# Two graph layers on 8 cores: first degrees from chunk 0's blocks, phases of four tiles, natural rows in ScalarE's DMA queue

## The chip, the cores and the metric

The kernel runs on the 8 cores of one Trainium2 chip. The cores do not exchange data: each computes 512 of the 4096 output rows and repeats the whole first layer for itself. The time is device microseconds of the slowest core, median over runs. The profile is one execution, read on its slowest core (core 7).

## The reference

Input is x (4096 x 256) and a dense 4096 x 4096 matrix adj, in float32. Cut to what matters here, the first layer is

```
deg  = jnp.sum(adj_matrix, axis=1)
dinv = (deg + 1.0) ** (-0.5)
aug  = dinv[:, None] * (adj_matrix + jnp.eye(n)) * dinv[None, :]
L0   = jax.nn.relu(aug @ x @ weight)
x    = _layernorm(x + L0)
```

The second layer uses adj three times for the core's own 512 rows: as adj @ x behind two sigmoid gates, as the mask of an attention whose scores are s_left[i] + s_right[j], and as adj @ (x @ W_gcnb). A residual and a layer norm follow. What the change touches is the first layer: a node tile can be used as a matmul operand only when its row sum (its degree) is known, since it is scaled by dinv first.

## The kernel before

A tile is 128 nodes (32 tiles), a chunk is 512 rows of adj (8 chunks, RT = 4 tiles each). Y = x @ weight is made first, per tile, in `y_batch`. The first layer then runs in **phases** (`PHASES`, eleven of them): eight phases of two source tiles, two of four and a last one of eight (24 to 31), in which the second layer is interleaved. In a phase every chunk i of rows gets one unit "L": a block of adj, transposed on the host so that source nodes lie on partitions, is loaded by DMA into one of six places of `raw` (512 KB a place), split by ScalarE into `part_hi` (`high`) and by VectorE into `part_lo` (`low`), and multiplied on TensorE against the phase's stationary tiles `sta_hi` and `sta_lo` (`unit`: 2 halves x tiles x 3 products of 128x512, so 12 matmuls for two tiles). The result of a chunk in a phase stays in two PSUM banks until VectorE adds it into `agg` (`keep`: two operations for each chunk and phase). Four tiles to a unit make units of two places.

The stationary tiles of phase k need the degrees of its tiles. The degree of a tile comes from two sides. The part of its rows right of the tiles done so far is loaded as natural rows, in pieces of 1024 columns (`row_pieces`, four buffers), which ScalarE sums along the row (`row_sum`). The part left of it is in blocks that already came by: GpSimd adds those up over the phases in `deg_left` (`left_sum`), and TensorE turns the sum into a column with one-column matmuls (`left_degrees`). VectorE adds both (`degrees`), GpSimd takes the power -0.5 (`roots`), ScalarE scales the tile (`stationary_high`), VectorE makes the rest (`stationary_low`), and TensorE waits for that at the start of each phase. For phase 0 there is no left part: all 4096 columns of two tiles come as eight pieces ahead of everything else. For tiles 0 to 3 all columns come as pieces.

Order: `plan` lists the units. `phase_steps` spreads the pieces for phase k+1 over the units of phase k, and SyncE issues blocks and pieces from that one list, in one DMA queue: a piece waits until its buffer is summed, a block until its place is free (`load_block` waits for `low` and, for summed blocks, for GpSimd). Each engine runs its part of the list in order.

## Time and profile before

| | us |
|---|---|
| median of three runs (lowest, highest) | 577.44 (577.25, 578.67) |
| the profiled execution | 576.86 |
| its span, core 7 | 575.0 |
| TensorE busy | 502.9 (87%) |
| VectorE busy | 450.5 (78%) |
| ScalarE busy | 329.0 (57%) |
| GpSimd busy | 282.8 (49%) |
| DMA queue of SyncE | 124.21 MB, 68.3% of 16 engines' span |

The shares are means over stages that differ: a stretch in which the first degrees are gathered, the two-tile phases, the four-tile phases and the last phase. The table of stretches below keeps them apart. A DMA share near 1 means that all 16 DMA engines had packets all the time; the GB/s beside it tell what that brought.

### The profile page before, as it was taken

The page shows a single profiled execution, that of the slowest core. Times are in us where ns is not written, and L with a number is a line of the kernel's source. Part 1 is how long each engine was busy: PE and PEld are TensorE (multiplying, and loading weights), DVE is VectorE, ACT ScalarE, POOL GpSimd, SP SyncE. Part 2 cuts the span into 40 slices and gives each one's busy share as a digit, 9 for nine tenths or more (in the row PEclk, how much of TensorE's full clock was granted, in tenths as well). Part 3 has the DMA queues.
Part 4 walks back from the last instruction along what each step waited for, and adds up shares of the span by engine and source line. Part 5 has one row for each costly group of instructions (what it writes and reads, how often), then busy time and mean ns, then how long its engine had stood idle before and what let it go on. Part 6 is the DMA issues. An engine that isn't in the chain of part 4 may idle for free.

```text
span 575.0 us, 6695 instructions; the slowest of 8 cores (570.7 to 575.0 us)
## 1 busy us (share of the span) xinstructions
PE 502.9 (87%) x2282; PEld 412.6 (72%) x2282; DVE 450.5 (78%) x627; ACT 329.0 (57%) x443; POOL 282.8 (49%) x214
## 2 busy tenths in 40 slices
PE   5169787889898989979999999999899998989894
PEld 4147665667687877858888888888688777867683
DVE  3136979797889999898676577569999998898835
ACT  4655756564846749464564366256777394856601
POOL 0114989899999978295253410035340725417001
PEclk9778999999999999999999999999999999999798
DMA  8999996999899999977699487974253372320000
GB/s 217 244 299 334 278 308 174 324 311 318 228 332 261 299 310 271 326 236 253 221 248 338 104 304 258 319 268 156 74 220 134 123 246 79 141 74 1 0 2 36
DMA packets 30530, 124.64 MB, mean 217 GB/s; under 512 B 4000, under 2 KB 5536, under 8 KB 24864
## 3 DMA queue, kind: packets, MB, share of 16 engines
q1 hardware_dynamic: 30496, 124.21, 68.3%
q8 instruction: 18, 0.29, 0.2%
q14 instruction: 16, 0.13, 0.1%
HBM read 123.67 MB, written 0.52 MB: 216 GB/s over the span
## 4 chain that ended last, share of the span: by engine, by line
PE 30%; POOLq 22%; issue 19%; DVE 10%; POOL 9%; DMA 5%; ACT 4%; DVEq 1%; SPq 0%; ACTq 0%
PE bank_a L489 13%; PE bank_l L489 13%; POOLq L984 11%; POOLq L982 9%; POOL deg_left L997 5%; DVE part_lo L591 4%; DMA pieces<-in_rows 4%; DVE agg L605 2%; DVE sta_lo L631 2%; PE bank_e L517 2%; DMA raw<-in_blocks 1%; POOL dinv L989 1%; ACT part_hi L858 1%; PE bank_e L489 1%; ACT pieces L900 1%
## 5 line engine op out<-in xcount | busy, mean ns | idle before, releaser
L591 DVE TENSOR_TENSOR part_lo<-raw,part_hi 128x1024 fp32r<-128x1024 f32 (+1 forms) x104 | 184.4, 1773 | 55.3 <-ACT part_hi L858 54.7
L858 ACT ACTIVATE part_hi<-raw 128x1024 fp32r<-128x1024 f32 (+1 forms) x104 | 143.6, 1387 | 113.5 <-POOL raw L967 31.1
L980 POOL TENSOR_TENSOR deg_left<-deg_left,raw 128x512 f32<-128x512 f32 (+1 forms) x100 | 176.9, 1769 | 20.7 <-DMA raw<-in_blocks 7.0
L489 PE MATMUL bank_l<-part_hi,sta_hi 128*128 128x512 f32 x288 | 116.2, 404 | 26.2 <-ACT sta_hi L865 12.5
L489 PE MATMUL bank_a<-part_hi,sta_hi 128*128 128x512 f32 x272 | 108.3, 398 | 26.6 <-DVE agg L605 17.1
L489 PE MATMUL bank_l<-part_hi,sta_lo 128*128 128x512 f32 x288 | 114.0, 397 | 0.0
L489 PE MATMUL bank_l<-part_lo,sta_hi 128*128 128x512 f32 x288 | 114.0, 396 | 0.0
L489 PE MATMUL bank_a<-part_lo,sta_hi 128*128 128x512 f32 x272 | 106.6, 392 | 0.0
L489 PE MATMUL bank_a<-part_hi,sta_lo 128*128 128x512 f32 x272 | 106.5, 392 | 0.0
L843 ACT ACTIVATE pieces<-pieces 128x1024 f32<-128x1024 f32 (+3 forms) x80 | 77.7, 971 | 32.3 <-DMA pieces<-in_rows 31.6
L997 POOL TENSOR_TENSOR deg_left<-deg_left,nodes 128x256 f32<-128x256 f32 x32 | 35.8, 1149 | 101.5 <-ACT deg_left L882 101.5
L489 PEld LDWEIGHTS bank_l<-part_hi,sta_hi 128*128 128x128 f32 x288 | 55.0, 191 | 40.8 <-DVE part_lo L591 13.0
L489 PEld LDWEIGHTS bank_a<-part_hi,sta_hi 128*128 128x128 f32 x272 | 51.6, 190 | 42.9 <-issue 25.7
L489 PEld LDWEIGHTS bank_l<-part_hi,sta_lo 128*128 128x128 f32 x288 | 55.1, 191 | 12.2 <-DVE sta_lo L631 0.3
L489 PEld LDWEIGHTS bank_l<-part_lo,sta_hi 128*128 128x128 f32 x288 | 55.1, 192 | 11.4 <-DVE part_lo L591 0.6
L605 DVE TENSOR_TENSOR agg<-bank_l,agg 128x512 f32<-128x512 f32 x84 | 54.4, 682 | 9.2 <-PE bank_l L489 8.0
L489 PEld LDWEIGHTS bank_a<-part_hi,sta_lo 128*128 128x128 f32 x272 | 51.5, 189 | 11.0
L489 PEld LDWEIGHTS bank_a<-part_lo,sta_hi 128*128 128x128 f32 x272 | 51.6, 190 | 10.3
L605 DVE TENSOR_TENSOR agg<-bank_a,agg 128x512 f32<-128x512 f32 x74 | 47.9, 680 | 3.2 <-PE bank_a L489 3.2
L989 POOL TENSOR_TENSOR dinv<-degp,half 128x2 f32<-128x2 f32 (+2 forms) x11 | 14.8, 1344 | 70.7 <-DVE degp L624 43.9
L489 PE MATMUL bank_e<-part_hi,sta_hi 128*128 128x512 f32 x80 | 33.0, 413 | 4.1 <-DVE part_lo L591 4.1
L631 DVE SCALAR_TENSOR_TENSOR sta_lo<-nodes,dinv,sta_hi 128x256 fp32r<-128x256 f32 x32 | 31.3, 1031 | 4.0 <-ACT sta_hi L865 4.0
(114 smaller groups left out, 598.3 us busy)
## 6 DMA issues: line engine op xcount, KB each, us to landing
pieces<-in_rows SPq DMA_DIRECT2D x66, 512.0 KB, 9.8
raw<-in_blocks SPq DMA_DIRECT2D x64, 512.0 KB, 9.7
raw<-in_blocks SPq DMA_DIRECT2D x32, 1024.0 KB, 7.2
raw<-in_own SPq DMA_DIRECT2D x8, 1024.0 KB, 5.1
pieces<-in_rows SPq DMA_DIRECT2D x8, 256.0 KB, 8.9
nodes<-in_xt SPq DMA_DIRECT2D x4, 512.0 KB, 8.7
nodes<-in_x SPq DMA_DIRECT2D x2, 1024.0 KB, 9.0
nodes<-in_x SPq DMA_DIRECT2D x1, 2048.0 KB, 15.5
```

The costliest lines, as they stand in the source:

```text
L489: ins = pe.matmul(banks[h][:], sta[:, s, h * P:(h + 1) * P], mov[:, cols], start=first and n == 0, stop=last and n == len(order) - 1)
L517: ins = pe.matmul(banks_of(u)[j // 2][:, (j % 2) * D:(j % 2 + 1) * D], sta[:, at], mov[:, h, :], start=h == 0 and m == 0, stop=h == H - 1 ...
L591: dve.tensor_tensor(part(part_lo, u), source(u), part(part_hi, u).bitcast(F32), ALU.subtract).then_inc(lo_ready, 1)
L605: dve.tensor_tensor(agg[:, u.i, h, :], banks[h][:], agg[:, u.i, h, :], ALU.add).then_inc(kept[h], 1)
L631: ins = dve.scalar_tensor_tensor(out=sta_lo[:, t % STA, :], in0=nodes[:, t, :], scalar=dinv[:, t:t + 1], in1=sta_hi[:, t % STA, :].bitcast ...
L843: act.activation(piece, piece, ACT.Copy, accum_out=deg_parts[:, st, w:w + 1]).then_inc(row_done, 1)
L858: act.activation(part(part_hi, u), source(u), ACT.Copy).then_inc(hi_ready, 1)
L980: ins = pool.tensor_tensor(to, p, q, ALU.add)
L982: pool.drain()
L984: pool.drain()
L989: pool.tensor_tensor(dinv[:, a:b], degp1[:, a:b], half[:, 0:b - a], ALU.pow).then_inc(dinv_ready, 1)
L997: pool.tensor_tensor(val[:, r, :], val[:, r, :], nodes[:, RT * c + r, :], ALU.add).then_inc(added, 1)
```

## The change

- The phases are (0,4), (4,8), (8,12), (12,16), (16,20), (20,24), (24,32): seven for eleven. Units stay two tiles wide in all but the last phase, so a chunk of a phase has two units and one result.
- Chunk 0's row of blocks (tiles 0 to 31, 16 loads of 512 KB, `START_SUMS`) is loaded first. Ten of the sixteen are summed on TensorE by one-column matmuls (`start_degrees`), six are added up by VectorE (`start_add`) and then summed on TensorE (`start_degrees_of_dve`). That gives the degrees of tiles 0 to 3. The blocks of tiles 4 to 23 stay in SBUF (in `nodes` and in `sta_hi`/`sta_lo` space, `stay`) until their phase uses them; those of tiles 24 to 31 are loaded again in the last phase.
- Chunk 0 is now the first chunk of a phase. In phases 0 and 1 the chunk k+1 is not added up by GpSimd but by TensorE, with a matrix of ones (`chunk_sum`), and ScalarE keeps that row (`keep_chunk_row`).
- Pieces of natural rows are needed for tiles 4 to 31 only. ScalarE issues them in its own DMA queue, four ahead of the one it sums (`load_rows`); SyncE's queue holds blocks and x only.

```
-PHASES = [(0, 2), (2, 4), (4, 6), (6, 8), (8, 10), (10, 12), (12, 14), (14, 16), (16, 20), (20, 24), (24, 32)]
+PHASES = [(0, 4), (4, 8), (8, 12), (12, 16), (16, 20), (20, 24), (24, 32)]
...
-    return i >= FIRST_SUMMED and k < phase_of(RT * i + RT - 1)
+    return i >= FIRST_SUMMED and k < phase_of(RT * i + RT - 1) and not row_summed(k, i)
+def row_summed(k, i):
+    return k < ROW_SUMMED and i == k + 1
...
+    step = RT if k == LAST else 2
+    return [(t, t + step) for t in range(a, b, step)]
...
-    first = a * P if a >= FIRST_SUMMED * RT else 0
+    first = a * P
+    if k == 0:
+        return []
...
-EARLY_Y = 4
+EARLY_Y = 2
+ROW_SUMMED = 2
...
+        self.stays = RT <= tiles[0] < 24
+        self.by_dve = n in (1, 3, 6, 8, 10, 12)
+START_SUMS = [Sum(n, (t, t + 2)) for n, t in enumerate([24, 26, 28, 30, 0, 2] + list(range(4, 24, 2)))]
...
             load_xt(-1)
-            for r in row_pieces(0):
-                load_row(r)
+            sp.dma_start(eye_sb[:], eye).then_inc(eye_in, 16)
+            for s in START_SUMS:
+                load_start(s)
...
+            def chunk_sum(u):
+                for t in range(u.count):
+                    for m, mov in enumerate((part(part_hi, u), part(part_lo, u))):
+                        ins = pe.matmul(bank_t[1][:], ones_r[:], mov[:, t * CHUNK:(t + 1) * CHUNK],
...
+            def start_degrees(s):
+                raw_loaded(pe, s)
+                block = source(s)
+                for t in range(s.count):
+                    for r in range(RT):
+                        ins = pe.matmul((bank_l + bank_a)[r][:, 0:1], block[:, t * CHUNK + r * P:t * CHUNK + (r + 1) * P], ones[:, 0:1],
...
+            def start_add(s, first):
+                raw_loaded(dve, s)
+                dve.tensor_tensor(start_sum, source(first) if s.done == 2 else start_sum, source(s), ALU.add)...
...
+            def load_row(n):
+                st, _, c0, c1 = ROWS[n]
+                if n >= PIECES:
+                    act.wait_ge(row_done, n - PIECES + 1)
+                act.dma_start(pieces[:, n % PIECES, 0:c1 - c0], rows[st * P:(st + 1) * P, c0:c1]).then_inc(row_in[n % PIECES], 16)
...
             def row_sum(r):
+                load_rows(n + PIECES)
                 act.wait_ge(row_in[n % PIECES], 16 * (n // PIECES + 1))
```

SyncE's queue from its first instruction on, before (in_w is the weight, in_xt the transposed x, in_rows natural rows, in_blocks the transposed blocks):

```order
L400 DMA nodes<-in_w 128x512
L378 DMA nodes<-in_xt 128x512
L378 DMA nodes<-in_xt 128x1536
L371 DMA pieces<-in_rows 128x1024 x8
L398 DMA raw<-in_blocks 128x1024
L408 DMA eye_sb<-in_eye 128x128
L371 DMA pieces<-in_rows 128x1024 x2
L398 DMA raw<-in_blocks 128x1024
```

The same place after the change:

```order
L469 DMA agg<-in_w 128x512
L435 DMA nodes<-in_xt 128x1024 x2
L471 DMA eye_sb<-in_eye 128x128
L467 DMA raw<-in_blocks 128x1024 x6
L465 DMA nodes<-in_blocks 128x1024 x6
L465 DMA stay<-in_blocks 128x1024 x4
L457 DMA raw<-in_blocks 128x1024 x20
L435 DMA nodes<-in_xt 128x1024
```

Sixteen loads of blocks stand where eight pieces stood, and no piece stands among the blocks any more.

ScalarE from the Y tiles to the first units of phase 0, before (L843 sums a piece, L858 makes part_hi, L865 scales a tile):

```order
L858 ACTIVATE part_hi<-nodes 128x512 x4
L843 ACTIVATE pieces,deg_parts<-pieces 128x1024 x8
L858 ACTIVATE part_hi<-raw 128x1024
L865 ACTIVATE sta_hi<-nodes,dinv 128x256 x2
L843 ACTIVATE pieces,deg_parts<-pieces 128x1024 x2
L858 ACTIVATE part_hi<-raw 128x1024
```

and after (L1017, L1024 and L1002 are the same three steps, L985 issues a piece):

```order
L1017 ACTIVATE part_hi<-nodes 128x1024 x2
L1017 ACTIVATE part_hi<-raw 128x1024 x2
L1024 ACTIVATE sta_hi<-nodes,dinv 128x256 x4
L985 DMA pieces<-in_rows 128x1024 x3
L985 DMA pieces<-in_rows 128x512
L1002 ACTIVATE pieces,deg_parts<-pieces 128x1024
L985 DMA pieces<-in_rows 128x1024
L1002 ACTIVATE pieces,deg_parts<-pieces 128x1024
L985 DMA pieces<-in_rows 128x1024
L1002 ACTIVATE pieces,deg_parts<-pieces 128x1024
L1017 ACTIVATE part_hi<-raw 128x1024
```

The two units of chunk 0 are split before the first scaling, the first pieces are issued after it, and three pieces are summed ahead of the third unit's `high`.

## Rows read from the trace of the kernel before

**Rows 1.** Stretches by stage: us, busy of PE, PEld, DVE, ACT, POOL, then clock, DMA share, GB/s.

```profile
0.00:29.00 29.00, 9.34 (x49) 8.87 (x49) 7.37 (x15) 15.13 (x25) 2.15 (x6) 0.86 0.90 231
29.00:62.00 33.00, 25.44 (x84) 18.49 (x84) 19.57 (x23) 20.40 (x29) 12.94 (x11) 0.81 0.99 313
91.00:120.00 29.00, 23.77 (x100) 18.15 (x100) 25.34 (x27) 20.32 (x32) 25.39 (x17) 1.00 0.87 258
29.00:261.00 232.00, 200.37 (x881) 161.01 (x882) 198.49 (x239) 140.66 (x212) 180.62 (x118) 0.97 0.92 285
261.00:360.00 99.00, 98.59 (x481) 83.33 (x480) 69.26 (x68) 53.53 (x63) 32.27 (x22) 1.00 0.76 252
360.00:575.00 215.00, 194.64 (x876) 159.33 (x874) 175.42 (x307) 119.64 (x143) 67.78 (x68) 0.97 0.36 125
```

**Rows 2.** The chain that ended last, in order of time: start us, us, what.

```profile
224.41 1.74 PE bank_t L542 x8
...
261.10 5.44 PE bank_l L489 x24
...
339.24 1.68 PE bank_t L501 x16
340.91 2.99 PE bank_e L517 x24
...
360.25 10.88 PE bank_l L489 x48
```

**Rows 3.** The page's costliest groups, three of them: busy us, mean ns, idle before.

```profile
L591 DVE TENSOR_TENSOR part_lo<-raw,part_hi 128x1024 fp32r<-128x1024 f32 (+1 forms) x104 | 184.4, 1773 | 55.3 <-ACT part_hi L858 54.7
L980 POOL TENSOR_TENSOR deg_left<-deg_left,raw 128x512 f32<-128x512 f32 (+1 forms) x100 | 176.9, 1769 | 20.7 <-DMA raw<-in_blocks 7.0
...
L605 DVE TENSOR_TENSOR agg<-bank_l,agg 128x512 f32<-128x512 f32 x84 | 54.4, 682 | 9.2 <-PE bank_l L489 8.0
```

**Rows 4.** Stretches of 10 us, columns as in the first group.

```profile
0.00:10.00 10.00, 2.93 (x12) 2.63 (x12) 2.38 (x8) 3.79 (x6) 0.19 (x4) 1.00 0.75 176
10.00:20.00 10.00, 6.37 (x36) 6.16 (x36) 3.88 (x6) 6.05 (x11) 0.00 (x0) 1.00 0.97 283
...
90.00:100.00 10.00, 7.99 (x33) 6.03 (x34) 9.47 (x11) 7.63 (x13) 9.10 (x8) 1.00 0.57 142
...
140.00:150.00 10.00, 6.25 (x27) 4.62 (x26) 7.53 (x9) 6.63 (x9) 9.10 (x9) 1.00 0.72 232
```

**Rows 5.** Waits of SyncE's DMA queue: us in total, times, longest.

```profile
SPq L388 <- DVE part_lo L591: 196.3, 34, 15.3
```

**Rows 6.** Timeline of the start: start us, us, engine, line, operation, tile.

```profile
13.42 0.33 PEld L517 LDWEIGHTS bank_t<-w_lo,part_hi 128*128 128x128 f32 x1
...
13.63 0.41 PE L517 MATMUL bank_t<-w_lo,part_hi 128*128 128x256 f32 x1
...
13.84 0.41 PE L517 MATMUL bank_t<-w_hi,part_lo 128*128 128x256 f32 x1
...
16.14 0.28 PE L517 MATMUL bank_t<-w_hi,part_lo 128*128 128x256 f32 x1
...
25.04 1.06 ACT L843 ACTIVATE pieces<-pieces 128x1024 f32<-128x1024 f32 x1 [1.75 <-DMA pieces<-in_rows]
...
28.95 1.19 PE L489 MATMUL bank_l<-part_hi,sta_hi 128*128 128x512 f32 x2 [12.54 <-ACT sta_hi L865]
```

**Rows 7.** The page's DMA issues: KB each, median us from issue to landing.

```profile
pieces<-in_rows SPq DMA_DIRECT2D x66, 512.0 KB, 9.8
```

**Rows 8.** Timelines of GpSimd, ScalarE and VectorE around 245 us: degrees to stationary tiles.

```profile
244.37 1.02 POOL L989 TENSOR_TENSOR dinv<-degp,half 128x4 f32<-128x4 f32 x1 [7.91 <-DVE degp L624]
...
246.21 1.70 ACT L865 ACTIVATE sta_hi<-nodes,dinv 128x256 fp32r<-128x256 f32 x4
...
249.99 5.78 DVE L631 SCALAR_TENSOR_TENSOR sta_lo<-nodes,dinv,sta_hi 128x256 fp32r<-128x256 f32 x4
```

More of the change, by code:

```diff
@@ L101, with __init__ @@
 LAST_BANKS = "lale" + "l" * (CHUNKS - 4)
+class Sum:
+    def __init__(self, n, tiles):
+        self.kind, self.n, self.tiles, self.count = "S", n, tiles, 2
+        self.width = 2 * CHUNK
+        self.stays = RT <= tiles[0] < 24
+        self.place = None if self.stays else 4 + tiles[0] // 2 if tiles[0] < RT else (tiles[0] - 24) // 2
+        self.by_dve = n in (1, 3, 6, 8, 10, 12)
+START_SUMS = [Sum(n, (t, t + 2)) for n, t in enumerate([24, 26, 28, 30, 0, 2] + list(range(4, 24, 2)))]
+STAYS = [s.tiles[0] for s in START_SUMS if s.stays]
+for _s in START_SUMS:
+    _s.done = sum(o.by_dve == _s.by_dve for o in START_SUMS[:_s.n + 1])
 class Unit:
@@ L115, in __init__ @@
         self.summed = kind == "L" and summed(k, i)
+        self.row_summed = kind == "L" and row_summed(k, i)
+        self.stays = kind == "L" and i == 0 and RT <= self.tiles[0] < 24
 def plan():
@@ L139, in plan @@
     held = {}
-    place = result = diagonals = sums = 0
-    loads, holders = [0] * RAW, [None] * RAW
+    place = 4
+    result = diagonals = sums = 0
+    loads, holders = [1] * place + [0] * (RAW - place), START_SUMS[0:place] + [None] * (RAW - place)
     part_place, part_holders = 0, [None] * PARTS
@@ L152, in plan @@
         part_place += places
-        if u.kind in "LA":
+        if u.kind in "LA" and not u.stays:
             place += place % places
@@ L156, in plan @@
             mine = slice(u.place, u.place + places)
-            u.before = [old for old in holders[mine] if old]
+            u.before = [old for old in holders[mine] if old and old.kind != "S"]
+            u.start_sums = [old for old in holders[mine] if old and old.kind == "S"]
+            if len(u.before) and u.before[0].kind == "L" and u.before[0].k == 0 and u.before[0].i == 0:
+                u.start_sums = [s for s in START_SUMS if s.tiles == u.before[0].tiles]
             holders[mine] = [u] * places
@@ L206, in phase_steps @@
     steps, done = [], 0
-    room = len(units) - AHEAD
+    start = ROWS_AFTER if k == 0 else 0
+    room = len(units) - AHEAD - start
     for j, u in enumerate(units):
         steps.append(("unit", u))
-        upto = min(len(rows), -(-len(rows) * (j + 1) // room))
+        upto = min(len(rows), max(0, -(-len(rows) * (j + 1 - start) // room)))
         steps += [("row", r) for r in rows[done:upto]]
@@ L238, in two_layers @@
         nodes = sb("nodes", [P, TILES, D])
+        with nc.sbuf_tensor("stay", [P, 2 * STA, D], F32) as stay:
+            pass
         sta_hi = sb("sta_hi", [P, STA, D], F32R)
@@ L339, in raw_loaded, with stays_at @@
         def raw_loaded(eng, u):
-            eng.wait_ge(raw_in[u.place], 16 * u.load)
+            if u.stays:
+                eng.wait_ge(stays_in[STAYS.index(u.tiles[0])], 16)
+            elif u.kind == "S":
+                eng.wait_ge(raw_in[u.place], 16)
+            else:
+                eng.wait_ge(raw_in[u.place], 16 * u.load)
+        def stays_at(tile):
+            if tile < 16:
+                return nodes[:, 2 * tile:2 * tile + 4, :].rearrange("p s d -> p (s d)")
+            s = 8 + 2 * (tile - 16) + (STA // 2 if tile >= 20 else 0)
+            return stay[:, s:s + 4, :].rearrange("p s d -> p (s d)")
         def source(u):
+            if u.kind in "LS" and u.stays:
+                return stays_at(u.tiles[0])
             if u.kind == "Y":
@@ L398, in load_block, with load_start @@
                 sp.dma_start(raw_block(u), src).then_inc(raw_in[u.place], 16)
+            def load_start(s):
+                u = next(u for u in UNITS if u.kind == "L" and u.i == 0 and u.tiles[0] <= s.tiles[0] < u.tiles[1])
+                block = blocks[BLOCK_AT[u.n]:BLOCK_AT[u.n] + P * u.count * CHUNK].rearrange("(p n) -> p n", p=P)
+                at = (s.tiles[0] - u.tiles[0]) * CHUNK
+                src = block[:, at:at + s.width]
+                if s.stays:
+                    sp.dma_start(source(s), src).then_inc(stays_in[STAYS.index(s.tiles[0])], 16)
+                else:
+                    sp.dma_start(raw_block(s), src).then_inc(raw_in[s.place], 16)
             sp.dma_start(w0_sb, w0).then_inc(w0_in, 16)
[L401 removed]
             load_xt(-1)
[L403 to L404 removed]
+            sp.dma_start(eye_sb[:], eye).then_inc(eye_in, 16)
+            for s in START_SUMS:
+                load_start(s)
             for k in range(LAST + 1):
                 for n, (what, step) in enumerate(phase_steps(k)):
[L407 to L409 removed]
+                    if what == "unit" and step.n == START[k] + XT_AT:
                         load_xt(k)
[L411 to L413 removed]
+                    if what == "unit" and step.kind in "LA" and not step.stays and not (k == 0 and step.i == 0):
                         load_block(step)
@@ L505, in y_batch, with start_degrees_of_dve @@
+            def start_degrees_of_dve():
+                pe.wait_ge(dve_summed, sum(s.by_dve for s in START_SUMS))
+                for t in range(2):
+                    for r in range(RT):
+                        pe.matmul((bank_l + bank_a)[r][:, 0:1], start_sum[:, t * CHUNK + r * P:t * CHUNK + (r + 1) * P], ones[:, 0:1],
+                                  start=False, stop=False)
             def y_batch(u):
```

166 lines of the change are left out of this document (116 added, 50 removed).

## The prediction

> **What bounds the kernel now.** I read the stretches by stage first, then the chain, then the costliest groups, and the start last.
>
> The stretches cut the span into four parts [rows 1]. Up to 29 us the first degrees are gathered and TensorE (PE) is busy 9.3 us. From 29 to 261 us the eight two-tile phases run, 29.0 us each: PE 200 of 232 us, VectorE (DVE) 198, GpSimd (POOL) 181, and the DMA engines at a share of 0.92 with 285 GB/s. From 261 to 360 us the two four-tile phases: PE 98.6 of 99 us, all else well below. The last phase takes 215 us and the change leaves its work as it is. Its start is where the chain has 48 matmuls of one bank in a row [rows 2].
>
> So the four-tile phases are bound by PE and can't get shorter, and what there is to win lies ahead of 261 us. A unit of two tiles is 12 matmuls, and 24 take 5.44 us [rows 2], so 2.72 us; eight units are 21.8 us, and a two-tile phase lasts 29. The cause is not one engine. In 91 to 120 us DVE and POOL are busy 25 us each of 29 [rows 1]. DVE's `low` takes 1.77 us in the mean, and each result costs two additions to `agg` of 0.68 us [rows 3], so a two-tile phase costs DVE 8 x 1.77 + 16 x 0.68 = 25 us and the same tiles in four-tile phases would cost a fifth less. DMA has stretches without a full load, 142 GB/s in 90 to 100 us and 232 in 140 to 150 [rows 4], while SyncE's queue waits 196 us in all for `low` to free a place, with pieces behind the waiting block [rows 5].
>
> **The change part by part.** The sum is made against the profiled execution, 576.86 us, whose span is 575.0 (1.9 us around it); the median of the runs shown is 577.44, so it stands 0.1% below.
>
> *Start.* Eight pieces (4.2 MB) leave the head of the queue and sixteen blocks of 0.524 MB, 8.39 MB, come in. With the weight (0.26), eight tiles of x (1.05) and the identity (0.07) 9.77 MB must land before the first degree is whole. 1.76 MB are there at 10 us [rows 4]. The remaining 8.0 MB take 28.3 us at the 283 GB/s of 10 to 20 us [rows 4] or 25.6 at the 313 of 29 to 62 us [rows 1]; I take 300, between two rows near full share, and have the last block at 36.7 us. PE sums it: eight one-column products, and sixteen instructions of that kind, two to a product, take 1.68 us [rows 2], so 1.68 us a block. Y's matmuls end at 16 us as now [rows 6]; ten blocks and VectorE's sum are 11 x 1.68 = 18.5 us, less than the 20.7 us until the last block lands, so that only the last one or two count: 2.5 us. Copying the degrees, the power (1.02), the scaling of four tiles (1.70) [rows 8] and the handovers between them make about 4.5; today the last piece's sum begins at 25.04 and the first matmul at 28.95, 3.9 us for two tiles [rows 6]. First matmul of the layer: 44 us, 15 later than now. Between the ends of the DMA rate and of PE's tail it is 41.5 to 47. VectorE's six additions, the identity on the diagonal and `high` and `low` of chunk 0's first two units all lie beside the loads and cost nothing. If the products run slower than in that row, this cover is gone: that is a rival below.
>
> *Phases of four tiles.* Tiles 0 to 15 give 32 results in place of 64, so 64 of DVE's operations of 0.68 us go [rows 3], 43.5 us of its time in the stretch where it is busy 198 of 232. POOL keeps 94 additions of the 107 and the diagonals. PE now needs 16 x 2.72 = 43.5 us for a phase of four, 2.9 for a Y batch of four tiles [rows 2], and 1.8 for the eight matmuls of `chunk_sum` in phases 0 and 1 (8 x 0.227, the same shape). Phase by phase:
> - Phase 0: 43.5 + 1.8 = 45.3. Its first matmuls may find the lower of the two clock levels, as they do now (granted clock 0.81 in 29 to 62 us [rows 1]), which doubles a unit's 2.72 us: I count 2.5. ScalarE sums three pieces before the `high` of the third unit, and issues the first pieces only after the scaling; a piece lands 9.8 us after issue in the median [rows 7], while the two units ahead cover 5.4 us and the clock's 2.5: I count 2.7 us of waiting. 50.5 us.
> - Phase 1: 43.5 + 2.9 + 1.8 = 48.2. POOL has 20 additions of 1.77 [rows 3] and short gaps behind them, some 38 us, on ten units in a row that PE passes in 27; the diagonals of the last two units and the power stand behind those in POOL's order. With the head start that six places give it POOL ends close to PE's last unit, and scaling (1.7) and rest (up to 5.8) follow [rows 8]. I count 3.8 us: 52.
> - Phase 2, with as many additions but its unsummed units at the end: 46.4 + 2.1 = 48.5. Phase 3, sixteen additions: 46.4 + 1.1 = 47.5.
>
> Together 198.5 us, so phase 4 starts at 242.5 in place of 261 us. The ends: nothing lost, 186.3 us from 41.5, at 228; all losses doubled, 210.7 from 47, at 258.
>
> DMA is checked by bytes. Phase 0 needs 14 blocks (7.34 MB) and 16 pieces (7.34), phase 1 14.2 MB with x, phase 2 13.1. Up to the end of phase 1 that is 38.6 MB, landed at 133 us at 300 GB/s, and 10 us later used: 143, and the phase ends at 146.5. At 285 GB/s it would be 149. So DMA is level with PE there and falls behind it afterwards.
>
> *Phases 4 and 5.* 43.5 + 2.9 + 1.7 (score rows [rows 2]) and 43.5 + 5.8, 97.4 us of PE. Today PE does that in 99; with two-tile units the new scaling has 2 us less cover at both ends. 99.4, so the last phase starts at 341.9 in place of 360.1.
>
> *Pieces in ScalarE's queue.* A piece no longer waits behind a block, nor a block behind a piece. What it costs ScalarE is 64 issues, and a piece now waits where ScalarE waits for a block or for POOL; four pieces in flight cover some 10 us. In the sum this part has no term of its own: it is why I let DMA run at 300 GB/s without the dips. The rows show 142 and 232 GB/s in two stretches where the queue held back [rows 4, 5].
> The Trainium skill, "DMA: Bandwidth & Descriptors", section "Issuing engines are not separate DMA queues", says that DMAs from several engines run on the same 16 DMA engines and that issuing from several saves only the time to initiate them. Taken alone this part would then be worth nothing; what that would do is the second of the rivals below.
>
> *Sum.* 575.0 - 360.1 + 341.9 = 556.8 of span, and 1.9 around it: 558.7, say **559 us**, 3% below.
>
> **The rivals.** *PE alone sets the pace.* No stage loses more than PE's own work: last phase at 228 + 97.4 = 325 us, 35 earlier: 542 us. For it: the two four-tile phases run so today. Against it: POOL and DMA are within 10% of PE in phases 0 to 2.
>
> *The second queue gives nothing.* The dips stay: (300 - 142) x 10 us and (300 - 232) x 10 us are 2.3 MB, 7.5 us at 300 GB/s, where DMA is level with PE: 566 us. For it: the transfers share the engines, and ScalarE's order now holds back the pieces. Against it: the dips stand where one queue waited for places.
>
> *The first degrees come slowly.* This ends on the other side. In the Y stage, until 14 us, PE needs 0.21 us from one matmul of 256 columns to the next, the pace of the lower clock level, and 0.33 for a weight load [rows 6]. If the one-column products, nearly all weight load, run at that level, a pass costs between 0.21 and 0.33 us in place of 0.105. At 0.21 a block takes 3.4 us, eleven 37 us from 16 us on, and the first matmul is at 58: 573. At 0.33 it is 5.3 us a block, first matmul at 79: 594. The point is a first matmul at 62 us, 0.24 us a pass; above it the kernel is slower than before. For it: at the start PE works at that level today until 14 us and pauses after 16. Against it: the products follow Y without a pause, as blocks wait for them then.
>
> **How the numbers follow.** Forecast (551 to 570) 0.52; PE alone 0.14; second queue gives nothing 0.13; slow first degrees 0.21, of which 0.14 slower than before, 0.05 within the bound below and 0.02 faster. About 0.3% is what a measurement of this kernel can tell from no change. Faster: 0.52 + 0.14 + 0.13 + 0.02 = 0.81, same 0.05, slower 0.14. The range goes from 544, near PE alone, to 578, past the near end of the last case; it leaves out 0.04 below and 0.14 above.
>
> **What would show it.** In the changed profile: the first matmul with sta_hi at 44 us (above 62 the start was wrong); phase 4's first matmul with new scaling at 242; DMA share near 1 until 150 us with no stretch below 250 GB/s; the last phase 215 us long. A wait of `high` for pieces above 10 us in phase 0, POOL ending the chain through phases 1 and 2, or a longer last phase would make the sum wrong.

## The result and the profile after

The changed kernel takes 590.22 us (median of 4 runs, 589.55 to 591.26); the kernel before, run beside it on the same chip, 578.06. The ratio is 1.0211, with an interval of 1.0187 to 1.0236: slower, where 3% faster was forecast. The profiled execution took 589.55 us with a span of 587.4 on core 1, the slowest; the eight cores lie between 577.1 and 587.4 us, where before they lay between 570.7 and 575.0.

The stretches of the profile after, cut where its phases begin (start, end, us, then busy of PE, PEld, DVE, ACT, POOL, granted clock, DMA share, GB/s), answer to [rows 1]:

```profile
0.00:29.00 29.00, 18.66 (x114) 18.66 (x115) 12.86 (x18) 6.14 (x6) 1.92 (x8) 0.85 0.92 280
29.00:56.00 27.00, 23.63 (x112) 23.57 (x112) 2.39 (x7) 1.70 (x4) 2.74 (x3) 0.50 0.58 180
56.00:117.00 61.00, 52.65 (x208) 41.77 (x208) 38.57 (x39) 39.24 (x62) 29.37 (x22) 0.87 0.92 286
117.00:169.00 52.00, 50.32 (x240) 42.12 (x240) 43.09 (x40) 32.59 (x51) 47.10 (x29) 1.00 0.84 270
169.00:218.00 49.00, 47.66 (x224) 39.73 (x224) 42.43 (x41) 30.22 (x47) 41.10 (x26) 1.00 0.83 279
218.00:269.00 51.00, 47.90 (x225) 40.00 (x226) 44.11 (x44) 28.71 (x42) 36.95 (x23) 1.00 0.78 248
269.00:372.00 103.00, 102.17 (x488) 85.63 (x487) 75.50 (x86) 52.69 (x74) 31.49 (x23) 0.98 0.63 207
372.00:587.00 215.00, 194.93 (x874) 159.62 (x874) 176.21 (x309) 119.18 (x143) 67.54 (x68) 0.98 0.35 126
```

The second row is new and is larger than the whole loss: of these 27 us PE is busy 23.6 at the lower clock level (granted clock 0.50), VectorE, ScalarE and GpSimd are busy 2.7 us at most, and the DMA engines run at a share of 0.58. What the change was to give is there too: tiles 4 to 15 take 151.1 us (117.66 to 268.76) where they took 170 (from 91.15 to the 261.10 of [rows 2]). The account against the kernel before: first matmul with `sta_hi` at 55.99 in place of 28.95 [rows 6], +27.0; tiles 0 to 3 61.7 in place of 62.2, -0.5; tiles 4 to 15 -18.8; tiles 16 to 23 103.8 in place of 99.15, +4.7; the last phase the same 215 us. Together +12.4 of span.

PE's timeline of the same core at 17 to 21 us: the last product of Y, then the one-column products, four records to a row (start us, us):

```profile
17.42 0.28 PE L628 MATMUL bank_t<-w_hi,part_lo 128*128 128x256 f32 x1
17.54 0.50 PE L604 MATMUL bank_l<-ones_r,raw 128*128 128x1 f32 x4
17.90 0.58 PE L604 MATMUL bank_a<-ones_r,raw 128*128 128x1 f32 x4
18.35 0.58 PE L604 MATMUL bank_l<-ones_r,raw 128*128 128x1 f32 x4
...
20.14 0.91 PE L604 MATMUL bank_l<-ones_r,raw 128*128 128x1 f32 x4
20.91 0.99 PE L604 MATMUL bank_a<-ones_r,raw 128*128 128x1 f32 x4
21.77 0.99 PE L604 MATMUL bank_l<-ones_r,raw 128*128 128x1 f32 x4
```

From 17.90 to 18.35 a row takes 0.45 us, 0.112 a pass; from 20.91 to 21.77 it takes 0.86, 0.21 a pass. The instruction is the same in these rows; the granted clock is 1.00 from 17.50 to 20.10 us and 0.50 from 20.90 to 25.00, and PE did not pause between them. The stretches of 10 us show the clock, and what the other engines do meanwhile:

```profile
20.00:30.00 10.00, 10.00 (x50) 10.00 (x49) 6.47 (x6) 2.12 (x2) 1.02 (x3) 0.51 1.01 329
30.00:40.00 10.00, 10.00 (x49) 10.00 (x48) 1.23 (x1) 0.00 (x0) 0.00 (x0) 0.50 0.98 306
40.00:50.00 10.00, 10.00 (x49) 10.00 (x48) 0.00 (x0) 0.00 (x0) 0.00 (x0) 0.50 0.41 144
50.00:60.00 10.00, 4.67 (x17) 3.69 (x16) 4.47 (x8) 1.79 (x5) 6.28 (x6) 0.50 0.40 89
```

The bytes came as reckoned: the last start block lands at 36.8 us. PE then works on the blocks until 52.6 us, and the DMA engines pause for some 12 us of 40 to 60, because the six raw places are full and ScalarE issues the first piece only behind the first scaling, at 54.16 us.

Phase 0, which follows, is the second long stretch. Below are the three long loads of pieces in the chain that ended last, ScalarE's waits for pieces in phase 0 (us in total, times, longest), and phase 0 as one stretch:

```profile
55.05 8.43 DMA pieces<-in_rows
...
68.23 10.25 DMA pieces<-in_rows
...
79.69 12.67 DMA pieces<-in_rows
```

```profile
ACT pieces L1002 <- DMA pieces<-in_rows: 15.0, 11, 4.1
```

```profile
55.99:117.66 61.67, 52.66 (x209) 41.82 (x209) 39.24 (x40) 39.90 (x64) 30.04 (x22) 0.87 0.92 287
```

PE's products of phase 0 make 46.1 us at the higher clock level (16 units of 2.72, 1.8 of `chunk_sum`, 0.8 of degree products). PE is busy 52.7 us, so 6.5 are the lower level, and it stands idle 9.0 us: 3.35 for `sta_lo`, 4.5 for `part_lo`, whose `high` stands behind the late pieces in ScalarE's order, and 1.1 ahead of phase 1.

Around the end of phase 3 the chain of waits (start us, us, what), and VectorE's timeline beside it:

```profile
265.75 3.00 issue
268.76 7.33 PE bank_l L555 x24
276.09 5.44 PE bank_a L555 x24
...
306.19 0.79 PE bank_t L589 x8
...
315.30 1.73 PE bank_t L653 x8
...
319.76 0.39 issue
320.14 5.72 PE bank_l L555 x24
...
358.84 1.68 PE bank_t L589 x16
```

```profile
264.53 3.00 DVE L859 TENSOR_SCALAR nodes<-ones_r,a_sb 128x128 f32<-128x128 f32 x4
267.44 3.44 DVE L708 TENSOR_TENSOR part_lo<-stay,part_hi 128x1024 fp32r<-128x1024 f32 x2
```

VectorE makes the four `a_rep` copies (L859) ahead of the `low` for which PE waits 3.00 us, and the 24 matmuls behind that wait, at a granted clock of 0.76, take 7.33 us in place of 5.44. The score rows (L653, 1.73) stand in phase 4, where before they stood ahead of 261 us [rows 2].

### The profile page after: what moved, and what is told of

It reads as the page before. It is cut to its first block, busy times and chain, and to the rows that moved or that the text cites. A ratio compares the mean times of both kernels' runs of the same rounds, so it can differ in the third digit from the quotient of the medians.

```text
span 587.4 us, 6969 instructions; the slowest of 8 cores (577.1 to 587.4 us)
## 1 busy us (share of the span) xinstructions
PE 537.9 (92%) x2482; PEld 451.1 (77%) x2482; DVE 435.2 (74%) x577; ACT 310.5 (53%) x425; POOL 258.2 (44%) x197
## 4 chain that ended last, share of the span: by engine, by line
PE 57%; issue 17%; DMA 7%; POOL 7%; DVE 5%; ACT 3%; POOLq 1%; SPq 1%; DVEq 1%; ACTq 0%
PE bank_a L555 26%; PE bank_l L555 25%; DMA pieces<-in_rows 5%; POOL deg_left L1166 5%; PE bank_e L628 3%; DVE part_lo L708 2%; DMA raw<-in_blocks 2%; DVE agg L722 1%; PE bank_e L555 1%; SPq L467 1%; ACT pieces L1059 1%; PE bank_t L589 1%; POOL rstd L1180 1%; POOL deg_left L1172 1%; DVEq L772 1%
## 5 line engine op out<-in xcount | busy, mean ns | idle before, releaser
L708 DVE TENSOR_TENSOR part_lo<-raw,part_hi 128x1024 fp32r<-128x1024 f32 (+1 forms) x110 | 175.6, 1619 | 49.3 <-ACT part_hi L1017 48.7
L1017 ACT ACTIVATE part_hi<-raw 128x1024 fp32r<-128x1024 f32 (+1 forms) x110 | 134.4, 1241 | 82.9 <-POOL raw L1136 26.9
L1149 POOL TENSOR_TENSOR deg_left<-deg_left,raw 128x512 f32<-128x512 f32 x88 | 148.0, 1682 | 21.3 <-DMA raw<-in_blocks 8.8
L1002 ACT ACTIVATE pieces<-pieces 128x1024 f32<-128x1024 f32 (+1 forms) x64 | 62.0, 968 | 15.0 <-DMA pieces<-in_rows 15.0
L555 PEld LDWEIGHTS bank_a<-part_hi,sta_hi 128*128 128x128 f32 x272 | 51.7, 190 | 20.2 <-issue 6.2
L555 PEld LDWEIGHTS bank_l<-part_hi,sta_lo 128*128 128x128 f32 x288 | 54.9, 191 | 15.9 <-DVE sta_lo L752 4.1
L555 PEld LDWEIGHTS bank_l<-part_lo,sta_hi 128*128 128x128 f32 x288 | 55.2, 192 | 11.0
L1158 POOL TENSOR_TENSOR dinv<-degp,half 128x4 f32<-128x4 f32 (+1 forms) x7 | 11.4, 1630 | 113.7 <-DVE degp L745 81.9
L752 DVE SCALAR_TENSOR_TENSOR sta_lo<-nodes,dinv,sta_hi 128x256 fp32r<-128x256 f32 x32 | 36.3, 1196 | 11.5 <-ACT sta_hi L1024 11.5
L1136 POOL TENSOR_TENSOR raw<-raw,eye_sb 128x128 f32<-128x128 f32 x32 | 30.1, 964 | 24.2 <-DMA raw<-in_blocks 22.7
L1024 ACT ACTIVATE sta_hi<-nodes,dinv 128x256 fp32r<-128x256 f32 x32 | 13.6, 499 | 51.1 <-POOL dinv L1158 51.1
L722 DVE TENSOR_TENSOR agg<-bank_l,agg 128x512 f32<-128x512 f32 x52 | 33.7, 681 | 8.6 <-PE bank_l L555 7.9
```

The lines of the kernel that those rows point to most:

```text
L555: ins = pe.matmul(banks[h][:], sta[:, s, h * P:(h + 1) * P], mov[:, cols], start=first and n == 0, stop=last and n == len(order) - 1)
L708: dve.tensor_tensor(part(part_lo, u), source(u), part(part_hi, u).bitcast(F32), ALU.subtract).then_inc(lo_ready, 1)
L722: dve.tensor_tensor(agg[:, u.i, h, :], banks[h][:], agg[:, u.i, h, :], ALU.add).then_inc(kept[h], 1)
L752: ins = dve.scalar_tensor_tensor(out=sta_lo[:, slot_of(t), :], in0=nodes[:, t, :], scalar=dinv[:, t:t + 1], in1=sta_hi[:, slot_of(t), :].b ...
L1002: act.activation(piece, piece, ACT.Copy, accum_out=deg_parts[:, st, w:w + 1]).then_inc(row_done, 1)
L1017: act.activation(part(part_hi, u), source(u), ACT.Copy).then_inc(hi_ready, 1)
```

## The experiments

Times are medians, ratios those to the kernel before on the same chip. "First matmul" is the first with `sta_hi`; it and the start of phase 1 are of the slowest core of the profiled execution.

| run | us | ratio (95%) | first matmul | phase 1 |
|---|---|---|---|---|
| changed kernel | 590.2 | 1.0211 (1.0187 to 1.0236) | 55.99 | 117.66 |
| e1 | 583.4 | 1.0105 (1.0055 to 1.0154) | 48.55 | 110.66 |
| e2 | 606.5 | 1.0492 (1.0453 to 1.0532) | 70.17 | |
| e6a | 581.9 | 1.0069 (1.0045 to 1.0094) | 47.25 | 107.52 |
| e3 | 593.2 | 1.0255 (1.0209 to 1.0301) | 59.15 | 113.80 |
| e6 | 580.2 | 1.0041 (1.0029 to 1.0054) | 45.24 | 99.72 |
| e10 | 591.2 | 1.0225 (1.0198 to 1.0253) | 57.50 | 112.61 |
| e12 | 590.8 | 1.0179 (1.0155 to 1.0203) | 59.19 | 113.69 |
| e9 | 586.9 | 1.0164 (1.0140 to 1.0189) | 56.01 | 115.47 |
| e4 | 591.4 | 1.0229 (1.0190 to 1.0268) | 56.46 | 113.34 |
| e8 | 584.5 | 1.0114 (1.0085 to 1.0143) | 38.85 | |
| e8b | 584.9 | 1.0127 (1.0106 to 1.0148) | 29.77 | |
| e5 | 600.2 | 1.0380 (1.0351 to 1.0408) | 29.08 | |
| e11 | 574.1 | 0.9944 (0.9926 to 0.9961) | 47.15 | 101.44 |
| e13 | 579.0 | 0.9979 (0.9966 to 0.9992) | 46.93 | 102.66 |

### Is it the one-column products? (e1, e2, e6a)

**e1**: VectorE adds thirteen blocks in place of six.

```diff
-        self.by_dve = n in (1, 3, 6, 8, 10, 12)
+        self.by_dve = 1 <= n <= 13
```

> VectorE adds blocks 2 to 14 of chunk 0 into start_sum (12 additions in place of 5) and TensorE multiplies only blocks 1, 15 and 16 and that sum: 32 one-column products in place of 88. Theory A (the one-column products run at the lower clock level, 3.4 us a block, and alone set the first degrees): the last start block lands at 37 to 40 us, two blocks of products and the small steps follow, so the first matmul with sta_hi comes at 45 to 48 us in place of 56.0, and the time falls by 6 to 10 us to 580 to 584. Rival B (the start is set by the DMA and the late pieces, whatever the products do): the first matmul comes earlier but phase 0 grows by as much, phase 1 still starts near 117.7 us, and the time stays at 588 to 591.

The first matmul came at 48.55 us, 7.4 earlier and half a us past the range of theory A, phase 1 began 7.0 us earlier, and the time fell by 1.0% (by the ratios): theory A, with the products still at the lower level. PE's timeline of its slowest core:

```profile
34.38 1.01 PE L604 MATMUL bank_l<-ones_r,stay 128*128 128x1 f32 x4 [13.37 <-DMA stay<-in_blocks]
...
44.19 0.99 PE L604 MATMUL bank_a<-ones_r,stay 128*128 128x1 f32 x4
48.55 1.19 PE L555 MATMUL bank_l<-part_hi,sta_hi 128*128 128x512 f32 x2 [3.37 <-ACT sta_hi L1026]
```

Three sums in a row, from 34.38 to 45 us, are what is left of the eleven.

**e2**: a wide product ahead of every second narrow one.

```diff
+                        if r % 2 == 0:
+                            pe.matmul(bank_e[0][:], w0_hi[:, 0, 0:P], w0_hi[:].rearrange("p h d -> p (h d)"), start=True, stop=True)
                         ins = pe.matmul((bank_l + bank_a)[r][:, 0:1], block[...], ones[:, 0:1],
```

> One 512-column product of w0_hi into the idle bank_e0 stands ahead of every second one-column product: 40 more matmuls, nothing taken away. Theory A1 (it is the clock: the narrow products leave it at the lower level): the granted clock of 20 to 50 us rises from 0.50 towards 1, a narrow pass takes 0.105 us in place of 0.21, a block 1.7 + 0.85 us in place of 3.4, and although there is more work the first matmul with sta_hi comes at 46 to 50 us and the time falls to 580 to 586. Rival A2 (a narrow product costs 0.21 us a pass whatever the clock): the first matmul moves back by 8.5 to 17 us, to 64 to 73 us, and the time rises to 598 to 607.

The time rose to 606.5 us, the number of A2, but not for A2's reason. PE's stretch and timeline:

```profile
30.00:40.00 10.00, 10.00 (x41) 9.22 (x41) 1.44 (x2) 0.00 (x0) 0.00 (x0) 0.50 1.01 327
```

```profile
44.05 0.77 PE L605 MATMUL bank_e<-w_hi 128*128 128x512 f32 x1
44.62 0.85 PE L606 MATMUL bank_a<-ones_r,nodes 128*128 128x1 f32 x4
45.33 0.77 PE L605 MATMUL bank_e<-w_hi 128*128 128x512 f32 x1
```

The clock stayed at 0.50, so that the edit only added work; it can't tell the pace at the higher level. The rows at 17 to 21 us of the changed kernel do, and they refute A2. A mixture that would keep the higher level was not found.

**e6a**: all sixteen blocks and the fold of the two halves on VectorE, four products on PE.

```diff
+        self.by_dve = True
...
+            dve.tensor_tensor(start_sum[:, 0:CHUNK], start_sum[:, 0:CHUNK], start_sum[:, CHUNK:2 * CHUNK], ALU.add)
...
+                for r in range(RT):
+                    ins = pe.matmul((bank_l + bank_a)[r][:, 0:1], start_sum[:, r * P:(r + 1) * P], ones[:, 0:1], start=True, stop=True)
```

> The changed kernel with all 16 start blocks added on VectorE, the two halves of the sum folded there (512 columns), and 4 one-column products in place of 88. Theory A (the narrow products on TensorE set the first degrees): the last block lands at 37 to 40 us, the last addition 1.2 us and the fold 0.7 us behind it, the products 1.7 us at the lower level, the small steps 3.5 us: first matmul at 44 to 47 us, some 3 us ahead of the run with 12 additions, and the time 578 to 582. Rival B (from there on the DMA sets phase 0): the time stays at 582 to 584.

First matmuls at 44.8 to 47.3 us over the cores, 581.9 us: as theory A says, though the step from e1 is within both intervals. What is left at the start are the landing of the blocks and the small steps: without the slow products the 44 us of the prediction were missed by 1 to 3.

### Is it the pause of the DMA engines? (e3, e6, e10, e12)

**e3** issues the first four pieces ahead of the first scaling, **e6** is e6a with the same, but held until the last start block has landed.

```diff
-            stationary_high(0)
+            act.wait_ge(stays_in[len(STAYS) - 1], 16)
             for n in range(PIECES):
                 load_row(n)
+            stationary_high(0)
```

(The wait is e6's alone; e6 has e6a's edit besides.)

> ScalarE issues the first four pieces ahead of the first scaling (beside the start blocks, at about 30 us) in place of behind it (54 us). Theory B (phase 0 is long since the DMA engines idle from 40 to 60 us and the pieces start late): the first matmul stays at 55 to 57 us, the DMA share of 40 to 60 us rises or the 2.1 MB are in before it, phase 0 loses 4 to 8 us of its 61.7, and the time falls to 582 to 586. Theory A alone (only the first matmul's time counts, phase 0 is long for other reasons): no change, 588 to 592.

> The run with all sums on VectorE, and the first four pieces issued by ScalarE when the last start block has landed (about 38 us) in place of behind the first scaling (about 45 us). Theory B (the idle DMA engines of 40 to 50 us are what phase 0 lacks): DMA share of 40 to 50 us rises from about 0.5 to 0.9, phase 0 loses 3 to 6 us, the time 573 to 578. Rival (as in the run with the pieces first, what phase 0 gains the next phases give back): within 1.5 us of the run with all sums on VectorE.

In e3 phase 0 shrank from 61.7 to 54.7 us, as theory B says, but the pieces shared the engines with the start blocks, the last of which landed at 44.5 us in place of 36.8, and the first matmul moved 3.2 us back. Phases 1, 2, 4 and 5 together took 3.7 us more on the slowest core, so that the last phase began at 372.4 us, in the changed kernel at 372.6: no gain. In e6 nothing pauses (DMA share 0.95 and more from 20 to 50 us), phase 0 takes 54.5 us and begins at 45; the time is 0.3% below e6a's, at intervals that overlap, nearer to the rival than to the 573 to 578 of theory B.

**e10** keeps the slow products and the late first matmul, and does other work under them; **e12** is the same with `keep_chunk_row` four units later.

```diff
+            act.wait_ge(stays_in[len(STAYS) - 1], 16)
+            for n in range(PIECES):
+                load_row(n)
+            for u in UNITS[START[0] + 2:START[0] + 6]:
+                high(u)
+            for r in ROWS[0:PIECES]:
+                row_sum(r)
             stationary_high(0)
```

(VectorE's `low` of these units and GpSimd's `left_sum` are moved ahead in the same way.)

> The changed kernel with its 88 narrow products left as they are, but the DMA kept going while they run: when the last start block has landed ScalarE issues the first four pieces, makes the high parts of units 3 to 6 and sums those pieces, VectorE makes the four low parts and GpSimd adds units 5 and 6, all ahead of the first scaling, so that raw places and pieces come free. Theory F (phase 0's end is set by the bytes that must land before it, some 17 MB behind the start blocks at 290 GB/s, so the DMA engines' idle time from 40 to 60 us is what counts, not the first matmul's time): the first matmul stays at 56 to 59 us, but phase 1 starts at 104 to 108 us in place of 117.7, and the time is 578 to 582. Rival A (phase 0 takes 54 us or more wherever it starts): phase 1 starts at 112 or later and the time is 586 to 591.

> The run with early splits, but ScalarE copies the row sums of chunk 1 (keep_chunk_row, for which it waited 12.2 us on TensorE and held up the splits behind it) four units later, when TensorE has long made them. The 88 narrow products stay. Theory F (phase 0's end is set by the bytes that must land before it): the DMA engines' pause of 60 to 80 us shrinks from 12 us to 4 to 6, the first matmul stays at 57 to 58 us, phase 1 starts at 106 to 110 us and the time is 581 to 586. Rival A (phase 0 takes 54 us or more wherever it starts): phase 1 starts at 111 to 114 us as in the run with early splits, and the time is 588 to 592.

Stretches of e10 and of e12 on their slowest cores:

```profile
70.00:80.00 10.00, 10.00 (x45) 8.26 (x44) 2.63 (x4) 3.20 (x7) 0.00 (x0) 1.00 0.21 61
```

```profile
70.00:80.00 10.00, 10.00 (x46) 8.24 (x45) 3.99 (x6) 6.13 (x12) 0.00 (x0) 1.00 0.51 155
```

e10 only moved the pause: ScalarE stood 12.2 us at the chunk row, and the share fell to 0.57 in 60 to 70 and 0.21 in 70 to 80 us. In e12 it was 0.80 and 0.51; the first matmul came 3.2 us later than in the changed kernel, and phase 1 began at 113.69, the number of rival A. Phase 0 took 54.5 us there, as on the slowest cores of e3, e6 and e11 (54.3 to 54.7).

The table sets the runs side by side over all eight cores: the time from the first matmul to the end of VectorE's `sta_lo` for phase 1 (2.2 to 2.5 us ahead of phase 1 on the cores where both were read), and how long ScalarE waits for pieces in it.

| run | first pieces issued | us | waits for pieces, us |
|---|---|---|---|
| changed kernel, odd cores | behind the first scaling | 56.1 to 59.2 | 12.8 to 15.0 |
| changed kernel, even cores | behind the first scaling | 50.5 to 52.7 | 5.7 to 7.3 |
| e1 | behind the first scaling | 50.7 to 59.7 | 6.7 to 17.1 |
| e6a | behind the first scaling | 49.6 to 58.3 | 6.3 to 15.9 |
| e2 | behind the first scaling | 51.0 to 56.0 | 6.5 to 14.8 |
| e3 | ahead of it | 50.2 to 53.4 | 4.1 to 6.4 |
| e6 | ahead of it | 49.6 to 55.3 | 5.3 to 8.4 |
| e12 | ahead of it | 49.1 to 52.1 | 2.8 to 4.8 |

So it is not the pause as such. In e3 the pause is as long and only comes later, and in e2 it is twice as long (DMA shares of 0.35, 0.01 and 0.05 in 40 to 70 us) without a longer phase 0. The stretches of e3 and of e2 on their slowest cores:

```profile
50.00:60.00 10.00, 6.63 (x30) 6.48 (x30) 1.31 (x5) 2.70 (x6) 3.53 (x3) 0.50 0.07 27
60.00:70.00 10.00, 6.65 (x19) 4.72 (x19) 7.97 (x7) 8.03 (x15) 5.09 (x4) 0.58 0.78 190
```

```profile
50.00:60.00 10.00, 10.00 (x43) 9.52 (x44) 0.00 (x0) 0.00 (x0) 0.00 (x0) 0.50 0.01 2
```

What e3, e6 and e12 have in common is that the first pieces are issued earlier, and with that ScalarE's waits for pieces fall. Pieces that come late cost 3 to 7 us on those cores that get through phase 0 last, and little on the others. But issuing them earlier does not win this time in e3 or e12: the first matmul moves back by 3.2, and phases 1 to 5 take the rest. Theory F's price for the total fell with that.

### The boundary ahead of phase 4 (e9)

```diff
-                if k == SETUP - 1:
-                    dve.wait_ge(consts_in, 16 * len(consts))
-                    for s in range(2 * H): ...
+                    if k == SETUP and START[k] + 6 <= u.n < START[k] + 10:
+                        s = u.n - START[k] - 6
+                        ins = dve.tensor_scalar(a_rep[:, s, :], ones[:], a_sb[:, s:s + 1], None, ALU.mult)
```

> The changed kernel; VectorE makes the four a_rep copies one at a time inside phase 4 (after its 7th to 10th unit) in place of all four at the boundary ahead of it. Theory E (the 3.00 us wait of TensorE at 265.75 us and the 1.9 us that the first unit behind it takes longer come from VectorE's 3.0 us of copies ahead of the unit's low part): phase 4's wait falls below 1.3 us, its first unit takes 5.5 to 5.9 us in place of 7.3, and the time falls by 3 to 5 us to 585 to 587. Rival (the wait has another cause): no change, 589 to 591.

586.9 us, and the chain at the same place:

```profile
266.33 0.07 issue
266.40 5.72 PE bank_l L555 x24
272.12 5.44 PE bank_a L555 x24
```

The wait is gone (3.00 to 0.07) and the unit behind it takes 5.72 us: theory E. The total is 3.3 us lower by the medians and 2.7 by the ratios, whose intervals just touch; the trace shows the cause, and the size is known to a us or so.

### The queue of its own (e4, e8, e8b)

**e4**: the changed kernel with `load_row` back in SyncE's list.

```diff
+                    if what == "row":
+                        load_row(step)
                     if what == "unit" and step.kind in "LA" and not step.stays and not (k == 0 and step.i == 0):
                         load_block(step)
```

> The pieces go back into SyncE's one list, as in the kernel before, the rest of the change stays; the first four are then also issued early, behind the first raw blocks, so this is to be read beside the run with the pieces first. Theory C (a queue of its own is worth something, since landings fell from 9.8 to 6 us): pieces and blocks land at 8 to 10 us again, phases 1 to 5 grow by 1 to 3 us each, and the time is 5 to 12 us above that of the run with the pieces first. Rival D (the second queue gives nothing, or its issues at 0.4 us on ScalarE cost as much as they bring): within 2 us of the run with the pieces first.

591.4 against 593.2 us with the pieces first and 590.2 in the changed kernel: no difference that the intervals allow. Landings rose to 6.8 (blocks) and 7.7 us (pieces) from 5.8 and 6.2. This has a price that the total hides: from the `sta_lo` of phase 1 to that of phase 2 the cores take 55.2 to 56.5 us, in e3 52.5 to 55.4 and in the changed kernel 51.5 to 53.6. On the slowest core the first matmul comes 2.7 us earlier than in e3, which about pays for it.

**e8**: the kernel before with its pieces issued by ScalarE; **e8b**: the same, with the first eight left in SyncE's list.

```diff
-                    if what == "row":
-                        load_row(step)
-                    elif step.kind in "LA":
+                    if what == "unit" and step.kind in "LA":
```

> The kernel before with its pieces issued by ScalarE in its own queue, nothing else of the change. Theory D (the second queue gives nothing): 575 to 580, as the kernel before, although the pieces' median landing falls from 9.8 us to near 6. Rival C (pieces that stand in line behind blocks hold up the degrees, so an own queue shortens the phase boundaries by 0.5 to 1 us each): 567 to 573.

> As the run of the kernel before with an own queue for the pieces, but its first eight pieces, those of the first degrees, stay ahead of the blocks in SyncE's list; ScalarE issues the pieces after them. Theory C' (a queue of its own costs 6 to 8 us at the start, since blocks then share the engines with the pieces that the first degrees wait for, and is worth little later): the first matmul is back at 29 to 30 us and the time is 575 to 579, level with the kernel before. Rival (the loss comes from issuing on ScalarE): the first matmul is back at 29 to 30 us and the time is still 581 to 585.

Both are slower than the kernel before, by 1.1 and 1.3%. In e8 SyncE issues six raw blocks while the pieces of the first degrees still load, and the first matmul moves to 34.9 to 38.9 us over the cores. In e8b it is back at 27.8 to 33.4, but phase 0 pays in its place: ScalarE's waits for pieces from 29 us to the end of phase 0 are, on the slowest core (us in total, times, longest),

```profile
ACT pieces L858 <- DMA pieces<-in_rows: 15.1, 8, 3.3
```

where the kernel before has 7.1 us in as many waits, and phase 1's `sta_lo` is done at 66.2 to 68.9 us over the cores, where it was done at 61.2 to 64.3. From there to the last phase's `sta_lo` the cores take 285 to 295 us, before 287 to 290. So C' held for the first matmul and missed for the time, which is the rival's; but some 5 of the 7 us stand in one phase, where ScalarE waits for data. That one list serves there what is needed first, and two share the engines, fits these waits and was not tried by itself.

### Phases of four tiles alone (e5)

```diff
-PHASES = [(0, 2), (2, 4), (4, 6), (6, 8), (8, 10), (10, 12), (12, 14), (14, 16), (16, 20), (20, 24), (24, 32)]
+PHASES = [(0, 2), (2, 4), (4, 8), (8, 12), (12, 16), (16, 20), (20, 24), (24, 32)]
```

(`EARLY_Y`, `XT_LOADS` and `SETUP` follow the new phases.)

> The kernel before (first degrees from natural rows, pieces in SyncE's list) with phases of four tiles from tile 4 on: 8 phases in place of 11, nothing else of the change. Theory A (the phases give the gain and the new start takes more than that): the first matmul stays near 29 us, phase 0 takes its 35 us, the second phase grows from 28 us to 34 to 38 since 16 pieces and 16 blocks (11.5 MB at 300 GB/s) must land in it, the four-tile phases take 49 to 53 us each as in the changed kernel, 29 + 35 + 36 + 5 x 51 + 215 = 570, and the time is 568 to 574, below the kernel before. Rival B (short phases cost nothing, the waits come from the bytes): the waits come back in longer phases and the time is 577 to 582.

600.2 us, worse than either theory. The stretches of its second to fourth phase, and GpSimd's timeline in the last of them:

```profile
64.21:106.65 42.44, 29.95 (x128) 23.86 (x129) 27.43 (x32) 28.73 (x46) 25.58 (x18) 0.90 0.96 292
106.65:160.64 53.99, 49.23 (x213) 40.31 (x213) 33.39 (x32) 26.43 (x33) 46.41 (x27) 0.92 0.66 223
160.64:224.00 63.36, 50.08 (x225) 40.64 (x225) 39.07 (x32) 34.31 (x43) 45.46 (x29) 0.92 0.80 260
```

```profile
199.04 9.34 POOL L980 TENSOR_TENSOR deg_left<-deg_left,raw 128x512 f32<-128x512 f32 x4 [0.16 <-issue]
```

The second phase has a DMA share of 0.96 throughout its 42 us. Behind it a unit is four tiles wide here, three fit in the six places, and GpSimd holds one for up to 9.34 us: the DMA share falls to 0.66 and 0.80. The changed kernel cuts its units to two tiles and gives the next chunk's sums to PE in phases 0 and 1; its phases 1 to 3 take 49 to 52 us. Which of the two does it was not tried, so that this run tells of long phases with wide units alone.

### A version that beats both (e11, e13)

**e11** is e6 and e9 together; **e13** is e11 with the pieces in SyncE's one list, as in e4.

> The run with all sums on VectorE and the pieces at the last start block, with the a_rep copies inside phase 4 as well. If both theories hold their gains add: 580.2 less 3 to 5 us, 575 to 577, a little below the kernel before (577 to 578). If the boundary wait has another cause, 579 to 581.

> The candidate (all sums on VectorE, a_rep copies inside phase 4) with the pieces in SyncE's one list in place of ScalarE's queue. Theory C' (one list keeps the order of need where the DMA engines are the limit, and two share them): 570 to 574, at or a little below the candidate's 574.1. Rival D (no difference): 573.5 to 575. Rival C (an own queue is worth something once the start is short): 576 to 582.

e11 takes 574.1 us, 0.56% below the kernel before and, by the ratios, 2.6% below the changed one: the gains of e6 and e9 add, and 0.5% more, which put it below the range expected and whose cause was not looked for. e13, on a chip on which the kernel before takes 580.5, is 0.21% below it; the ratios' intervals do not meet, so here the own queue is worth 0.35%, some 2 us. SyncE's waits in e13 up to 110 us show what one list does:

```profile
SPq L433 <- ACT pieces L1013: 52.1, 17, 18.6
```

With one list a piece that waits for its place holds up the blocks behind it: in 40 to 50 us e13's DMA share is 0.41, e11's 0.95. That does not make phase 0 longer; the time is lost in the next one, as in e4: from the `sta_lo` of phase 1 to that of phase 2 the cores of e13 take 55.1 to 55.4 us, those of e11 52.7 to 55.3. That is rival C, at its small end.

## Why the prediction was wrong

Step by step, on core 1 of the changed kernel, against a forecast of 556.8 us of span and 587.4 measured:

- **Start: 44 us forecast, 55.99 measured, +12.0. This is the step that failed most.** The bytes were right (the last block lands at 36.8 us, 36.7 forecast), Y ended 1.5 us late, and the 4.5 us of small steps took 3.4 (52.6 to 55.99). The term that was wrong is "eleven sums of 1.68 us", which were to lie beside the loads. Its row [rows 2] stands in the midst of wide matmuls at granted clock 1.00; here the clock fell to 0.50 within the second sum, and a block took 3.4 us. The argument against the rival, that the products follow Y without a pause, was true as a fact and told nothing: PE did not pause, and the clock fell all the same. e1 and e6a took 7.4 and 8.7 us back by taking products away.
- **The rival "the first degrees come slowly"** had this mechanism, at its near end of 0.21 us a pass and a first matmul at 58, with a chance of 0.21. Its price missed: it put 573 us to that, and a loss only above 62. By the same sum a first matmul at 56 leaves 571 us, still faster than before; that the kernel came out slower took phase 0 as well.
- **Phase 0: 50.5 forecast, 61.7 measured, +11.2. The second step that failed.** Its terms were 45.3 of PE's work, 2.5 for the lower clock level and 2.7 of waiting; measured are 46.1, 6.5 and 9.0. Of the waiting 3.35 us are for `sta_lo` (four rows of VectorE, 5.45 us, from 55.88) and 4.5 stand behind pieces: ScalarE waits 15.0 us for them in all, past the 10 us that the prediction itself named as a sign of being wrong. The check by bytes let DMA run at 300 GB/s without a stop, though six places and four pieces bound what can be under way while the first degree is missing; 144 and 89 GB/s came of it in 40 to 60 us. That 3 to 7 us on the slowest cores go with the late pieces is shown by e3, e6 and e12; some four remain in them (54.3 to 54.7 us), so that part of the terms was too low even with the pieces in time. That issuing the pieces earlier is enough to win time is refuted by e3 and e12.
- **Phases 1 and 2: 52 and 48.5 forecast, 51.5 and 48.9 measured.** The sums met, but in part by luck. The boundary waits took 1.2 and 1.3 us where 3.8 and 2.1 were counted, and degree products that no term held (1.7 and 0.8), with slower first units, made up for it. In e11, whose phase 1 begins 16 us earlier, the two take 54.5 and 51.7 us on the slowest core, and in the first of them the chain runs through GpSimd up to 143.8 us, which the prediction had named as a sign against its sum.
- **Phase 3: 47.5 forecast, 50.7 measured, +3.2.** The boundary lacked VectorE's four `a_rep` copies; SETUP moves them with the phases, and I had not followed that step. e9 shows it.
- **Phases 4 and 5: 99.4 forecast, 103.8 measured, +4.4.** The 97.4 of PE left out the degree products (0.79 and 1.68 in the chain above). Beside them stand 1.9 us of the unit behind the 3.00 us wait, of which 1.6 go with the copies (e9), 1.4 of two more waits at boundaries (0.39 and 1.03), and 0.6 by which three units behind such breaks take longer than 5.44: 103.8. The last two come to the 2 us allowed for less cover; that less cover is their cause is not shown.
- **Last phase: 215 forecast, 214.8 measured.** (The sum's 360.1 is 360.25 in [rows 2], which is worth 0.15 us.)
- **Pieces in ScalarE's queue.** The second rival let this part be worth nothing, and alone it is worth less: e8 and e8b lose 1.1 and 1.3%, e4 finds no difference in the total, e13 finds 0.35% in its favour once the start is short. The pieces' median landing fell from 9.8 [rows 7] to 6.2 us in the changed kernel, and e4, which undoes part of this, takes the same time.
The Trainium skill, "DMA: Bandwidth & Descriptors", section "Issuing engines are not separate DMA queues", has DMAs of several engines interleave on the same 16 DMA engines and lets issuing on several save only the time to initiate them. The total of e4 agrees with that; e8, e8b and e13, from 1.3% lost to 0.35% won, show that the order of service and who is held up count besides, and there the measurement decides.

## What to carry to other kernels

Price an operation by a row with the same work around it: a duration taken between wide matmuls at full clock was half of what a run of one-column products took. If a change makes the first result later, ask what will be waited for right behind it and when that is issued: here pieces issued only behind the first scaling cost ScalarE 15 us of waits, while issuing them ahead of it brought little or nothing in the total (e3, e6, e12). Check a step by its parts and not by its sum: phases 1 and 2 met theirs with other parts than were reckoned. A queue of its own moves waits: it costs where one list keeps the order of need, and pays a little where a transfer waiting for its place would hold up others.

## What the runs showed that was not expected

- A stream of one-column products without a pause does not keep TensorE at its higher clock level: 0.51, 0.50 and 0.50 granted in 20 to 50 us at PE busy 10.00 of 10, and 0.50 also with a wide product after every four passes (e2).
- The cores drew apart: 577.1 to 587.4 us in the changed kernel, the four odd ones 584.5 and more, the four even ones 579.1 and less; before, all eight within 4.3 us. In 60 to 70 us core 1 gets 265 GB/s where core 0 gets 316. It is not the odd cores as such: in e9, whose start is the same, cores 0, 3, 4 and 6 take 57.0 to 59.3 us from the first matmul to the `sta_lo` of phase 1 and their neighbours 1, 2, 5 and 7 take 49.6 to 53.7. One core of each two neighbours is slower in this stretch; why, and what decides which, was not tried.
